# A graph attention kernel on eight cores: another order of its opening, and output constants made later

### What is the reference?

```python
b, m, d = atom_embeddings.shape            # h = relu(layernorm(x))
q = (atom_embeddings @ Wq + bq).reshape(b, m, h, d)
k = (atom_embeddings @ Wk + bk).reshape(b, m, h, d)
v = (atom_embeddings @ Wv + bv).reshape(b, m, h, d)
scores = jnp.einsum('bmhd,bnhd->bhmn', q, k) * scale
scores = scores + jnp.transpose(edge_bias[edges], (0, 3, 1, 2))
scores = jax.nn.leaky_relu(scores, NEG_SLOPE)
scores = jnp.where((edges > 0)[:, None, :, :], scores, -1000000000.0)
attn = jax.nn.softmax(scores, axis=-1)
out = jnp.einsum('bhmn,bnhd->bmhd', attn, v).reshape(b, m, h * d)
return out @ Wp + bp                       # added to x
```

### What does the change do?

TensorE's opening is reordered: 25 dummy products in place of 28, then the folds and the bias product, only then the transposes of h and the counts; the four query products are interleaved with ranks and gathers, ahead of the gathers of masks; the bias is turned earlier; of the first four steps only two keep dummy products, and 2 in place of 3 follow the first counts. The doubled copy of Wq moves from VectorE to GpSimd, behind a load issue. ScalarE rounds the folded weights before it copies `h_stack`, and does all queries before masks and keys. VectorE does the low parts of the weights and the bias before counts, ranks and one-hots of tile 0. The output constants (`fold_output` and the copy of their result) move from step 1 to step 5, and the product that uses the mean from step 5 to 7. One bank and some waits change accordingly.

```diff
-WARM_UP = 28
+WARM_UP = 25
...
-            return t_bank if t else (t_bank, turn_banks[1], odd_row_bank, t_bank)[f]
+            return t_bank if t else (t_bank, turn_banks[0], odd_row_bank, t_bank)[f]
...
             pool.wait_ge(wts_in, 16)
             load_adj(1)
+            nc.gpsimd.tensor_scalar(wq_twice[:, :, :].rearrange("p c (z d) -> p c z d", z=2),
+                                    wq.unsqueeze(2).to_broadcast([P, HP, 2, D]), 1.0, 0.0, ALU.mult, ALU.add).then_inc(wq_doubled, 1)
...
# TensorE, in a step
-                if s == 1:
+                if s == 5:
                     fold_output()
...
-                if 0 <= s < 4:
+                if s in (0, 1):
                     keep_warm(2, turned_bank)
-                if s == 5:
+                if s == 7:
                     pe.wait_ge(mean_ready, 1)
...
# TensorE, the opening
             pe.wait_ge(warm_ready, 1)
             keep_warm(WARM_UP)
 
+            pe.wait_ge(wts_in, 16)
+            pe.wait_ge(wq_doubled, 1)
+            fold_scores(0)
+            fold_scores(1)
+            fold_bias()
+
             pe.wait_ge(ident_ready, 1)
             pe.wait_ge(h_lo, 2)
...
             count(0)
-            keep_warm(3, t_bank)
+            turn_bias()
+            keep_warm(2, t_bank)
+            fill_q(0, 0)
             rank(0)
-            pe.wait_ge(wq_doubled, 1)
-            fold_scores()
-            fold_bias()
-            for f in range(2):
-                gather_keys(0, f)
+            fill_q(0, 1)
+            gather_keys(0, 0)
+            fill_q(0, 2)
+            gather_keys(0, 1)
+            fill_q(0, 3)
             gather_masks(0)
-            turn_bias()
-            for c in range(2):
-                fill_q(0, c)
             count(1)
-            for c in range(2, HP):
-                fill_q(0, c)
+            fill_q(1, 0)
             rank(1)
+            gather_keys(0, 2)
             fold_constants()
-            for f in range(2, 4):
-                gather_keys(0, f)
+            gather_keys(0, 3)
             fill_beta(0)
-            fill_q(1, 0)
...
# ScalarE, the opening
+            high_weights(0)
+            high_weights(1)
             act.wait_ge(h_turned, 1)
...
-            high_weights(0)
-            high_weights(1)
-            for f in range(2):
-                copy_keys(0, f)
-            copy_masks(0)
             act.wait_ge(folded, 3)
             for c in range(HP):
                 high_q(c)
-            for f in range(2, 4):
+            copy_masks(0)
+            for f in range(4):
                 copy_keys(0, f)
...
# VectorE, the opening
-            nc.vector.tensor_copy(wq_twice[:, :, :].rearrange("p c (z d) -> p c z d", z=2),
-                                  wq.unsqueeze(2).to_broadcast([P, HP, 2, D])).then_inc(wq_doubled, 1)
...
             dve.wait_ge(consts_ready, 6)
-            count_used(0)
-            take_ranks(0)
-            for f in range(4):
-                mark(0, f)
             low_weights(0)
...
+            count_used(0)
+            take_ranks(0)
+            for f in range(4):
+                mark(0, f)
             low_q(0)
             low_q(1)
             count_used(1)
             low_q(2)
             take_ranks(1)
-            for f in range(2):
-                mark(1, f)
+            low_q(3)
             dve.wait_ge(fold_ready, 3)
...
-            low_q(3)
+            for f in range(2):
+                mark(1, f)
```

More of the change, by code:

```diff
@@ L965, in keep_warm, with fold_scores @@
                     pe.matmul(bank[:, :], warm[:, :], warm[:, :].unsqueeze(1).to_broadcast([P, 4, P]), start=True, stop=True)
[L967 to L973, removed]
+            def fold_scores(a):
+                rows = both[a]
+                for c in range(HP):
+                    last = pe.matmul(fold_banks[a][:, (D + 1) * c:(D + 1) * c + D + 1], wq_twice[rows, c, :], wk_bias[rows, c, :],
+                                     start=True, stop=True)
+                last.then_inc((fold_half, fold_ready)[a], 1)
             def fold_bias():
@@ L1037, in gather_keys @@
                     pe.wait_ge(h_lo, 2)
+                if t == 0 and f == 1:
+                    pe.wait_ge(folded, 3)
                 if t >= 1:
@@ L1073, in fill_q @@
                     use("misc", q_split, 2)
-                elif c == 2:
-                    pe.wait_ge(t_copied, 2)
                 for a in range(2):
@@ L1087, in fill_beta @@
                     pe.wait_ge(folded, 3)
+                    pe.wait_ge(t_copied, 2)
                 else:
@@ L1286, in value_weights @@
             def value_weights():
-                act.wait_ge(fold_ready, 5)
+                act.wait_ge(fold_ready, 4)
                 for a in range(2):
```

### What did one profiled run look like?

The page is one execution under the profiler, slowest core; times in us unless marked ns, Lnnn a source line. Parts: engine busy times, 40 slices in busy tenths (PEclk is TensorE's granted clock), DMA queues, the critical chain, the costliest instruction groups (busy, mean ns, idle before and its releaser), DMA issues.

```text
span 141.6 us, 4669 instructions; the slowest of 8 cores (138.6 to 141.6 us)
## 1 busy us (share of the span) xinstructions
PE 123.6 (87%) x1634; PEld 102.5 (72%) x1634; DVE 116.5 (82%) x478; ACT 95.2 (67%) x266; POOL 88.5 (63%) x158
## 2 busy tenths in 40 slices
PE   6968849999989868999999799979989999999960
PEld 2436638777868766978889678868978899998550
DVE  1858684877999999999989999999997889998510
ACT  3463874967599765987977198978936996636400
POOL 6913005788688858898988887888844536533000
PEclk9999995999999999999999999999999999999999
DMA  4786993808300800080006300000000000000001
GB/s 84 88 122 89 142 159 43 208 5 150 148 2 5 142 6 7 0 148 5 5 0 106 64 5 5 0 0 5 2 5 21 0 5 2 5 2 21 2 9 28
DMA packets 3231, 6.53 MB, mean 46 GB/s; under 512 B 1282, under 2 KB 1538, under 8 KB 3202
## 3 DMA queue, kind: packets, MB, share of 16 engines
q0 software_dynamic: 1296, 4.19, 19.6%
q1 hardware_dynamic: 1906, 1.97, 5.6%
HBM read 9.57 MB, written 0.79 MB: 73 GB/s over the span
## 4 chain that ended last, share of the span: by engine, by line
PE 39%; DVE 27%; DMA 11%; issue 9%; POOL 8%; ACT 1%; SPq 1%; DVEq 0%; POOLq 0%
DVE w L1505 7%; PE bank L1155 7%; DMA wts<-weights 6%; DVE onehot L1469 5%; PE bank L1137 5%; DMA adj_bf<-adj_both 5%; PE bank L1162 4%; DVE w L1534 4%; POOL a_line L895 4%; PE bank L1113 3%; PE bank L1046 3%; PE bank L1114 3%; PE bank L1111 3%; PE bank L1174 3%; DVE shift_neg L1619 2%
## 5 line engine op out<-in xcount | busy, mean ns | idle before, releaser
L895 POOL TENSOR_SCALAR a_line<-w,a_bias 128x256 f32<-128x256 f32 x64 | 35.3, 552 | 19.9 <-DVE a_bias L1638 14.8
L1534 DVE SCALAR_TENSOR_TENSOR w<-w,shift,a_line 128x256 f32<-128x256 f32 x64 | 34.1, 537 | 0.9 <-POOL a_line L895 0.9
L1505 DVE TENSOR_SCALAR_CACHE_REDUCE w<-bank 128x256 f32<-128x256 f32 x64 | 24.4, 415 | 3.3 <-PE bank L1114 2.5
L1306 ACT ACTIVATE t_sb<-bank 128x512 fp32r<-128x512 f32 x32 | 19.2, 606 | 10.2 <-PE bank L1127 6.9
L1155 PE MATMUL bank<-nat_sb,pt 128*64 128x65 f32 x512 | 21.9, 227 | 1.8 <-ACT pt L1343 1.5
L1113 PE MATMUL bank<-t_sb,q_hi 128*128 128x256 f32 x64 | 23.2, 365 | 0.0
L1343 ACT ACTIVATE pt<-bank 128x512 f32<-128x512 f32 x32 | 19.1, 597 | 3.8 <-PE bank L1137 3.7
L1155 PEld LDWEIGHTS bank<-nat_sb,pt 128*64 128x64 f32 x512 | 17.7, 137 | 4.1 <-issue 2.5
L918 POOL TENSOR_TENSOR q_lo<-q_full,q_hi 128x256 fp32r<-128x256 f32 x24 | 19.1, 797 | 2.0
L1137 PE MATMUL bank<-ident,w 128*128 128x128 f32 x128 | 19.6, 275 | 0.0
L1114 PE MATMUL bank<-t_sb,q_lo 128*128 128x256 f32 x64 | 17.9, 279 | 0.0
(11 more groups left out here) (144 smaller groups left out, 266.4 us busy)
## 6 DMA issues: line engine op xcount, KB each, us to landing
adj_bf<-adj_both POOLq DMA_DIRECT2D x7, 512.0 KB, 6.4
adj_bf<-adj_both POOLq DMA_DIRECT2D x2, 256.0 KB, 9.0
stack_store<-h_stack SPq DMA_DIRECT2D x1, 512.0 KB, 2.6
wts<-weights SPq DMA_DIRECT2D x1, 386.0 KB, 10.2
wts<-weights SPq DMA_DIRECT2D x1, 260.0 KB, 8.7
x_rows<-x_by_tile SPq DMA_DIRECT2D x2, 128.0 KB, 2.9
x_res<-x_by_half SPq DMA_DIRECT2D x1, 256.0 KB, 2.6
out<-out_sb SPq DMA_DIRECT2D x8, 32.0 KB
```

The costliest lines, as they stand in the source:

```text
L895: nc.gpsimd.tensor_scalar(a_line[:, i % 4, :], w[:, i, :], 5.0, a_bias[:, i:i + 1], ALU.mult, ALU.add)\
L1306: nc.scalar.activation(t_sb[:, t % 2].rearrange("p g t j -> p t g j")[:, 2 * f:2 * f + 2], keys_bank(t, f)[:, :].rearrange("p (t j g) -> p ...
L1505: nc.vector.tensor_scalar(w[:, i, :], row_banks[p % 2][:, SLOTS * u:SLOTS * u + SLOTS], 0.25, LEAST, ALU.mult, ALU.max, accum_out=wmax[:, ...
L1534: nc.vector.scalar_tensor_tensor(w[:, i, :], w[:, i, :], shift[:, i:i + 1], a_line[:, i % 4, :], ALU.add, ALU.max).then_inc(y_ready, 1)
```

### How long did it take before?

| what | value |
|---|---|
| time, median of 3 runs | 142.7 us (142.49 to 145.25) |
| the profiled execution: its own time | 143.37 us |
| its slowest core (6): span | 141.6 us |
| spans of the eight cores | 138.6 to 141.6 us |
| busy on core 6: TensorE, VectorE, ScalarE, GpSimd | 87%, 82%, 67%, 63% |
| chain that ended last, by engine | TensorE 39%, VectorE 27%, DMA 11%, issue 9%, GpSimd 8% |
| the same chain, its largest loads | weights 6%, adjacency 5% |

### Faster or slower?

The edit saved 2.6% of the run time.

The changed kernel took 138.92 us (median of 4 runs), the kernel before 143.97 us over four runs that include the three of the table above. The ratio is 0.9738, 95% interval 0.9706 to 0.9771: 2.6% faster, some 3.7 us.

A forecast was written before the change was run, and what follows sets the result against it. It took the opening as bound by loads and a serial chain, later VectorE and TensorE together. Gains of 1.2 us (opening) and 0.7 us (steps) summed to -1.9 us, giving 140.8 us, range 138.8 to 143.0.

The forecast's parts named there:

- The folds start near 11.9 us: Opening, TensorE: weights in by 10.5 us, then GpSimd's load issue of 0.58 us and the copy, then the folds.
- TensorE idles from about 8.2 to 11.9 us: Opening, before the folds: if the clock halves in this wait, folds, bias and transposes cost up to 2.8 us more.
- 1.2 us of 2.5 is kept: Opening: first scores start some 2.5 us earlier; after the possible clock cost, 1.2 us counted as gain.
- The serial chain behind the folds: Opening: queries start near 15.8 us, ScalarE's rounding, masks and key copies end near 22 us, then scores start.
- Leaving step 1 ... I count 0.7 us: Early steps: constants free 1.7 us of TensorE, dropped dummies 0.9; work returns in the sixth step; 0.7 us gain counted.
- The strongest case for slower: Halved clock through the queries, late masks and keys delay first scores 1.5 us: 144.5 us; slower by over 2%: 0.08.

### Why was the prediction right in its direction and half in its size?

It said 140.8 us, 1.9 us less than 142.7, with the likeliest outcome within 2%. Measured were 138.92 us and a ratio of 0.9738, some 3.7 us: the outcome to which it gave a chance of 0.29. The time lies 0.12 us inside the range of 138.8 to 143.0. Of its 1.9 us, 1.2 stand for an opening that brought about 3.7, and 0.7 for a move within the steps that brought nothing, so that the time fell inside the range is in part luck. Below, the folds are the products of Wq with Wk, pair N is the N-th of 32 pairs of query groups, and step N holds its scores.

**The main cause, as the runs show it.** The reordered opening brings the first scores forward from 24.2 to 20.6 us in the median core (profiled executions), and the end of the kernel moves by the same amount, from 139.6 to 135.9. With only the later output constants and the fewer dummy products in the steps, and the old opening, the time stayed (ratio 1.0008, interval 0.9964 to 1.0052). Two things make up the opening's gain. The first is order: cores whose clock averaged over 0.99 went from 138.7 us in the median (31 of 128 cores, in a larger set of runs) to 136.3 (19 of 24), 2.4 us; in that larger set itself the new opening alone, with the old steps, had 136.4 (13 of 24). The second is TensorE's granted clock, which before fell to 0.5 near 21 us on seven of eight cores: the slowest core went from 140.65 us to 137.0 in the median run, 3.65 us, so some 1.25 us more than the cores that keep their clock. Nine dummy products in the kernel before, in the hole ahead of the fall, brought 0.6% alone (ratio 0.9936, 0.9911 to 0.9961), which is 0.9 us and so near the size of this second part. How the rest divides between the clock and cores with late loads was not measured.

One measurement doesn't fit the plain sum. With the new opening and the old steps the ratio was 0.9889 (0.9792 to 0.9986), short of 0.9738: in two of its three runs a single core with a mean clock of 0.957 took 139.4 or 139.6 us. The changed kernel had such a core too, 139.8 us at 0.97, in one of its four runs, of 141.56 us; its ratio rests on the other three. Whether the move within the steps makes such cores rarer is open.

**"The folds start near 11.9 us", with the weights in by 10.5.** This step failed. They started at 8.8 us in the median. The forecast read the landing off the slowest core's trace, where the weights came late. GpSimd's list issues its next load only when they are there; on core 3 of the kernel before:

```profile
7.26 0.58 POOL L850 DMA_DIRECT2D adj_bf<-adj_both  x1
```

That issue was at 7.2 to 7.4 us on seven of eight cores, on the profiled slowest at 10.72. What held the folds at 12 us on the others was TensorE's list, with transposes, counts, dummy products and ranks in front; the copy of Wq on VectorE, itself behind the work on h, was done by 9.5 to 10.6 us. Both had to move: with the copy back on VectorE the folds started at 10.7 us. The copy on GpSimd took 0.63 to 0.88 us, about what was reckoned (0.54).

**"TensorE idles from about 8.2 to 11.9 us", the clock halves, and 1.2 us of 2.5 is kept.** This failed with the step before it. The wait was 0.74 us or less, and two of eight cores fell. What the forecast priced does exist: with the copy put back on VectorE seven of eight cores fell, the folds took 2.65 us in place of 1.58 on one of them, and the kernel took as long as before (ratio 1.0015). On a core with weights as late as it had read, the price was higher than it said: with the new opening and the old steps, a core whose load issue came at 10.28 us had its folds at 11.67, close to the forecast, ran 6.8 us at the halved clock and started its scores at 25.44 us, against 25.16 on the late core of the kernel before. Of the 2.5 us nothing was kept there, where the forecast kept 1.2. Its error was to take one late core for all eight: the other cores had no such wait to pay for. The fall near 21 us, which the new order removes, stood inside its 2.5 us, as it set the old 25.16 us, with that fall in it, against a new chain at full clock; it had no term of its own.

**The serial chain behind the folds** (folds and transposes, `h_stack`, rounding, masks, keys, scores) was right but for one wait and near in size: from the folds at 11.9 to the first scores at 22.7 us it was forecast to take 10.8 us, and it took 11.8 in the median core (8.8 to 20.6): 11.5 on core 3, where the clock held, 12.5 on core 0, where it fell. The wait that it left out is ScalarE's for the last of the four key gathers, 0.53 us on both cores. So the first scores came 2.1 us earlier than forecast: 3.1 us by the folds' start, less 1.0 us of a longer chain.

**"Leaving step 1 ... I count 0.7 us"** for the output constants and dummy products. This failed: the term is nothing. With this part alone the first steps did get shorter, and pair 5 came 2.4 us earlier, but pair 7 came 0.1 us earlier. The way from pair 5 to pair 6 took 5.6 us on a core where it had taken 3.7, and VectorE was busy for all of it, while TensorE, with the 1.7 us of constants, was busy 4.6 us. So the forecast was right that the work comes back beside a VectorE that is itself the chain, and wrong to credit 0.7 us nevertheless: the lead was spent on VectorE. The same is seen with the opening in place: the lead of 5.9 us at pair 5 is 3.6 at pair 7.

**The strongest case for slower**, the halved clock through the queries and 144.5 us, did not happen in the changed kernel: on the two cores that fell, the lower clock ended by 14.7 us and so reached little more than the first of the four queries (13.5 us on). With the copy back on VectorE it lasted to between 17.5 and 20.1 us on five cores, and ate all of the gain and no more. (Its delay of 1.5 us on 142.7 makes 144.2 us; the rest of its 144.5 has no term.)

The three dummy products fewer are part of the gain, which the forecast used for the length of the wait and did not price. With 28 in the changed kernel, run in another set, the ratio to the kernel before was 0.9824 (0.9778 to 0.9869) and the folds started 1.0 us later.

### What carries over to other kernels?

An opening is a chain through several engines' lists, and an item moves forward only if every list lets it: folds put first on TensorE with VectorE's order left alone made this kernel 1.7% slower. Before one prices a load or a start from the trace, it is to be looked up on all cores; the slowest core of one execution may be slowest by an accident, here weights that land 1.5 to 3.5 us late, on 4 of the 64 cores in the eight profiled executions. Such a core is to be priced by itself: with the new opening three of them had spans of 139.7 to 141.2 us, close to the 141.6 of the one before. And a saving in the early steps of a pipeline is real only if it is still there at a later milestone: starts of the same item, some steps on, show where it was given back.

### What did the runs show of the hardware?

TensorE's clock fell to 0.5 (from 2.4 to 1.2 GHz) without any long stand, and the length of the wait alone does not tell whether it falls. On core 3 of the kernel before the longest wait ahead of the fall was 1.32 us, with one of 0.74 behind it and one short product between; core 0 had the same two waits (the first is shown) and its clock held:

```profile
19.58 0.19 PE L1032 MATMUL bank<-used,lower 128*128 128x64 bf16 x1 [1.33 <-DVE cnt_sums L1451]
```

In the changed kernel it fell on core 0 near 11.3 us, behind a wait of 0.73 us and 2.2 us of folds and bias products, and held on core 3 behind one of 0.74 us. What decides between such cores these runs do not show; that filling the hole keeps the clock on more of them they do (81 of 96 cores against 21 of 128). The price was 3.4 us at the lower clock, or 6.8, and spans 1.3 us above the median (137.2 against 135.9) on the two cores that fell in the changed kernel.

The length of a row of dummy products is not a constant: 28 of them took 7.51 to 9.04 us on the cores of one execution. The difference lies in their pace at the start: near 6 us the core with 9.04 us took 1.36 us for three of them, while the core with 7.51 us took 1.24 us for five. The granted clock is recorded as 1.00 on both there, so this has to be read from the products. The Trainium skill, "TensorE: Matmul & The Clock Gate", Part 1, says that the number of slow products at the start varies from run to run; the traces agree (core 1 took 7.52 us for its 28 in one profiled execution and 8.99 in another with the same opening), and show that it varies among the cores of one execution too. Fewer dummies risk the clock, more of them delay the chain: with 25, 19 of 24 cores kept a mean over 0.99 and the folds started at 8.8 us; with 28 it was 37 of 40 cores and 9.8 us. No number between was run.
